# Last expert stage: first tile table over five images, two images' rows sent between tiles, final additions in halves; opening: index casts behind the norm

**Profiler page.** One profiled execution on the slowest core, in us unless ns is written; L12 is line 12 of the kernel. 1 busy time (PEld: TensorE's weight loads), 2 busy tenths in 40 slices (PEclk: granted clock), 3 DMA queues, 4 the chain that ended last, 5 costly groups with the idle time before them and its releaser, 6 DMA issues. The chain is left out here.

```text
span 2212.8 us, 44512 instructions
## 1 busy us (share of the span) xinstructions
PE 1774.9 (80%) x10980; PEld 1391.5 (63%) x10981; DVE 1546.8 (70%) x4832; ACT 1197.6 (54%) x2708; POOL 953.9 (43%) x953
## 2 busy tenths in 40 slices
PE   2588666898588888999895866797859999888986
PEld 2234566898344344899884434686657777687986
DVE  6998887689677777655776667557765777754564
ACT  4455776799233233777674333565664444454653
POOL 0000234444113443665442377777510446466664
PEclk9999766999699999999997877889969999989998
DMA  3002002232200010233341112235330002023373
GB/s 79 0 0 76 15 27 60 60 99 74 86 11 29 29 58 27 65 98 101 105 117 39 53 52 79 79 107 171 116 117 21 27 33 59 31 69 97 106 216 102
DMA packets 183598, 154.35 MB, mean 70 GB/s; under 512 B 40294, under 2 KB 162822, under 8 KB 183362
## 3 DMA queue, kind: packets, MB, share of 16 engines
q1 hardware_dynamic: 153410, 92.37, 15.6%
q0 software_dynamic: 29952, 59.26, 7.9%
HBM read 85.33 MB, written 68.79 MB: 70 GB/s over the span
## 5 line engine op out<-in xcount | busy, mean ns | idle before, releaser
L1706 POOL DMA_INDIRECT returned<-rows_second_choice x488 | 506.9, 1039 | 370.7 <-DVE rows_second_choice L1631 151.7
L1492 PE MATMUL psum<-rows_first_choice 128*128 128x128 f32 x2816 | 387.3, 282 | 28.7 <-DVE rows_first_choice L1612 27.8
L1263 POOL DMA_INDIRECT dispatched<-rows_first_choice,slot x192 | 191.5, 998 | 487.1 <-DVE rows_second_choice L1159 434.9
L1492 PEld LDWEIGHTS psum<-rows_first_choice 128*128 128x128 f32 x2816 | 352.0, 196 | 38.0 <-DVE rows_first_choice L1612 36.7
L1502 PE MATMUL psum<-expert_weights,rows_first_choice 128*128 x2240 | 325.4, 284 | 28.3 <-DVE rows_second_choice L1628 11.8
L1502 PEld LDWEIGHTS psum<-expert_weights,rows_first_choice 128*128 128x128 f32 x2240 | 284.4, 195 | 41.7 <-issue 37.4
L1562 ACT ACTIVATE rows_first_choice<-psum,bias_columns 128x128 f32<-128x128 f32 x832 | 238.7, 374 | 106.9 <-PE psum L1492 105.3
L1263 POOL DMA_INDIRECT dispatched<-rows_second_choice,slot x192 | 187.6, 977 | 58.5 <-issue 58.2
L1263 POOL DMA_INDIRECT dispatched<-rows_first_choice,expert_weights x64 | 62.0, 969 | 267.2 <-DVE rows_first_choice L1157 249.9
L1545 ACT ACTIVATE rows_first_choice<-expert_weights 128x512 f32 x216 | 137.3, 636 | 40.2 <-issue 40.1
L1484 PE MATMUL psum<-identity,rows_second_choice 128*128 128x128 f32 x488 | 138.4, 285 | 16.2 <-DMA rows_second_choice<-dispatched 16.1
(11 more groups left out here) (416 smaller groups left out, 3814.3 us busy)
## 6 DMA issues: line engine op xcount, KB each, us to landing
rows_second_choice<-dispatched SPq DMA_DIRECT2D x488, 65.0 KB
rows_second_choice<-returned SPq DMA_DIRECT2D x10, 1024.0 KB, 5.5
returned<-rows_second_choice POOLq DMA_INDIRECT x488
expert_weights<-in_L_ffn_w SPq DMA_DIRECT2D x3, 2048.0 KB, 8.6
expert_weights<-returned SPq DMA_DIRECT2D x6, 1024.0 KB, 5.4
channel_major<-returned SPq DMA_DIRECT2D x6, 1024.0 KB, 5.7
residual<-in_x SPq DMA_DIRECT2D x8, 512.0 KB, 7.3
rows_second_choice<-returned SPq DMA_DIRECT2D x8, 512.0 KB, 4.0
```

Of the source, the lines that this page charges most:

```text
L1263: pool.indirect_dma_start(out=self.k.dispatched, out_offset=bass.IndirectOffsetOnAxis(ap=self.slot[:, b % 2, c, t:t + 1], axis=0), in_=sel ...
L1492: ins = pe.matmul(k.ps[:, self.PSH + u % 2, j * P:(j + 1) * P], self.wc[:, u % 2, j * P:(j + 1) * P], self.xt[:, u % 2, :], start=True, st ...
L1706: pool.indirect_dma_start(out=k.returned[0:N * self.K, :], out_offset=bass.IndirectOffsetOnAxis(ap=self.rt[:, u, C:C + 1].bitcast(I32), ax ...
```

**Timings so far.**

| | us |
|---|---|
| median of three runs | 2220.1 |
| profiled execution, its own time | 2214.52 |
| its span | 2212.8 |
| PE busy | 1774.9 (80%) |
| DVE busy | 1546.8 (70%) |
| POOL busy | 953.9 (43%) |
| load of one input image (512 KB), issue to landing | 7.3 |
| load of one returned image (1 MB), issue to landing, median | 5.7 |
| last result of the last stage leaves GpSimd | 2198.38 |
| last first-layer products of the last stage start on PE | 2193.42 |

**Computes.**

```python
logits = jnp.einsum('bsd,de->bse', x, gate_w) + gate_b          # 16 experts
probs = jax.nn.softmax(logits, axis=-1)
top_probs, top_idx = jax.lax.top_k(probs, 2)
top_probs = top_probs / jnp.sum(top_probs, axis=-1, keepdims=True)
dispatch = jnp.sum(jax.nn.one_hot(top_idx, n_experts, dtype=x.dtype) * top_probs[..., None], axis=-2)
h1 = jnp.einsum('bsd,edh->bseh', x, w1)
h2 = jnp.einsum('bsd,edh->bseh', x, w2)
hidden = jax.nn.silu(h1) * h2
expert_out = jnp.einsum('bseh,eho->bseo', hidden, w3)
return jnp.einsum('bseo,bse->bso', expert_out, dispatch)
...
x = x + _L0_conv_ref(_ln_c(x), ...)      # the opening normalises x for this
...
t = t + _L3_ffn_ref(_ln_t(t), ...)       # the last stage adds this and stores
```

**Change tried.** In `opening`, DVE runs the norm of the input first and casts four index tables made by GpSimd behind it. In the last layer the first table is drawn up from five images (64 tiles in place of 48); the rows of image 6 are no longer sent before the tiles but in the tile loop, two transfers at every second tile from tile 0, and those of image 7 two at every fourth tile from tile 16 (before: two at every tile from tile 12). In layer 1 the rows of image 7 go at every second tile in place of every one. In the last stage each addition is cut in two halves, each at a tile step of its own, and the steps of loads, additions and stores are set later.

```diff
@@ opening
-            dve.wait_ge(s_set.h, 7)
+            norm.vector(dve)
             dve.wait_ge(s_made.h, 8)
             dve.tensor_copy(k.rank[:], int_rank[:])
             dve.tensor_copy(k.region[:], int_region[:])
             dve.tensor_copy(k.partition[:], int_part[:])
             dve.tensor_copy(k.tile_no[:], int_tile[:])
-            norm.vector(dve)
@@ LastStage
-    LOAD_AFTER = (96, 98, 100, 102, 112, 128)
+    LOAD_AFTER = (112, 114, 116, 118, 120, 128)
     COMPLETE = 128
-    ADD_AT = (88, 91, 94, 97, 104, 120, 136)
-    STORE_AFTER = (108, 111, 114, 117, 124, 140)
+    ADD_AT = (104, 108, 112, 116, 120, 126, 138)
+    STORE_AFTER = (122, 126, 130, 134, 138, 142)
...
-    def add(self, dve, b, c):
+    def add(self, dve, b, c, h):
+        half = slice(h * TPB // 2, (h + 1) * TPB // 2)
         if c == 0:
             dve.wait_ge(self.s_each[b].h, self.s_each[b].base + 16)
         else:
-            dve.wait_ge(self.s_add.h, 2 * b + c)
-        xs = self.k.x[:, b * TPB:(b + 1) * TPB, :]
-        dve.tensor_tensor(xs, xs, self.rooms[b % len(self.rooms)][:, :, c * C:(c + 1) * C],
+            dve.wait_ge(self.s_add.h, 4 * b + 1 + h)
+        xs = self.k.x[:, b * TPB:(b + 1) * TPB, :][:, half]
+        dve.tensor_tensor(xs, xs, self.rooms[b % len(self.rooms)][:, half, c * C:(c + 1) * C],
                           ALU.add).then_inc(self.s_add.h, 1)
 
     def vector_step(self, dve, t):
         for b, s in enumerate(self.ADD_AT):
             for c in range(2):
-                if t == s + c:
-                    self.add(dve, b, c)
+                for h in range(2):
+                    if t == s + 2 * c + h:
+                        self.add(dve, b, c, h)
@@ Router, Experts
-FIRST_IMAGES = 4
-LATER = B - FIRST_IMAGES + 1
+FIRST_IMAGES = (4, 4, 4, 5)
+HELD_FROM = (7, 7, 7, 6)
...
     def send_most(self, pool):
-        for b in range(B - 1):
+        for b in range(HELD_FROM[self.layer]):
             self.send(pool, b)
...
-    dict(pe=(0, 4, 5, 7), dve=(0, 2, 6, 8, 9), act=(2, 4, 7), send=8),
-    dict(pe=(0, 4, 5, 8), dve=(0, 2, 6, 9, 10), act=(2, 4, 7), send=9),
-    dict(pe=(0, 6, 8, 12), dve=(0, 3, 9, 13, 14), act=(3, 6, 10), send=12),
-    dict(pe=(0, 6, 8, 12), dve=(0, 3, 9, 13, 14), act=(3, 6, 10), send=12),
+    dict(pe=(0, 4, 5, 7), dve=(0, 2, 6, 8, 9), act=(2, 4, 7), send={7: (8, 1)}),
+    dict(pe=(0, 4, 5, 8), dve=(0, 2, 6, 9, 10), act=(2, 4, 7), send={7: (9, 2)}),
+    dict(pe=(0, 6, 8, 12), dve=(0, 3, 9, 13, 14), act=(3, 6, 10), send={7: (12, 1)}),
+    dict(pe=(0, 6, 8, 12), dve=(0, 3, 9, 13, 14), act=(3, 6, 10), send={6: (0, 2), 7: (16, 4)}),
...
         for t in range(T):
             u = t % RING
-            if t == start:
-                route.slots_known(pool, B - 1)
-                pool.wait_ge(*route.sent(B - 2, (B - 1) % 2))
-            if 0 <= t - start < TPB:
-                route.send_tile(pool, B - 1, t - start)
+            for b, (start, every) in held.items():
+                if t == start:
+                    route.slots_known(pool, b)
+                    pool.wait_ge(*route.sent(b - 1, b % 2))
+                n = t - start
+                if 0 <= n < TPB * every and n % every == 0:
+                    route.send_tile(pool, b, n // every)
             pool.wait_ge(*self.when("y_guarded" if self.guard else "y_read", t + 1))
```

**After the run.** New time over old: 0.9835, so faster.

The changed kernel took 2180.6 us, the median of four runs (2177.24 to 2184.11 us), against 2218.0 us for the kernel before beside it: ratio 0.9835, 95% interval 0.9807 to 0.9863, which is 36.6 us less (30 to 43 us).

What follows compares the result with a forecast made beforehand. The prediction took DVE's queue to bound the opening, GpSimd's queue the middle of the last expert stage, and mostly DVE's waits for returned images the tail. Gains of 4.8 + 5 + 8 = 17.8 us gave 2202 us, range 2188 to 2213 us.

Steps and rivals of the forecast that it cites:

- Opening: Kernel start: DVE's statistics begin when the first image lands, 7.3 us after issue, not at 13.24 us; gain 4.8 us.
- Middle: Last expert stage: GpSimd's queue binds; filled idle time and 16 more tiles start tile 64 near 2054 us; gain 5 us.
- Tail: Last additions: later, half-size additions save 8 us of some 15 us of waits, mostly DVE waiting for a returned image.
- The rival: Last stage: five 1 MB loads within eight tiles delay tile rows and DVE 20 us, near 2228 us; slower: chance 0.05.

**Why the prediction was wrong: the direction was right, the size by half.**

The forecast was 2202 us, in a range of 2188 to 2213 us, and the kernel took 2180.6 us. The forecast gain was 17.8 us, the sum of 4.8 us in the opening, 5 us in the middle of the last expert stage and 8 us among the last additions. The change gave 36.6 us (30 to 43 us by its interval). In the two traces, which lie 30.4 us apart, the three terms are 7.7, 13.4 and 9.1 us. The main cause of the outcome is the middle of the last stage: the spread-out sends of image 7 together with the first table of five images gave 13.4 us there.

**Opening: right mechanism, the term too small.** The prediction let DVE start with the first image, and took for its landing the 7.3 us that the profile before gives for the image loads. In that trace only the last two of the eight loads have a landing (view of the tile `residual` before, up to 20 us):

```profile
DMA to landing us min/median/max: 7.2/7.3/7.4
```

In the changed kernel's trace the first load landed after 4.2 us, the second after 5.5 us and the last two after 8.2 and 8.3 us; the first five had been issued within some 4 us. DVE started at 4.99 us in place of 13.24 us, and 7.9 us reached the first send of layer 0. With the opening alone the kernel took 2210.2 us, ratio 0.996 (0.9945 to 0.9975), which is 8.9 us less (5.5 to 12.2 us): by the timed runs nothing later took it back.

**Middle: the step that failed.** The prediction held that the length of GpSimd's queue binds, noted that the change removes none of its operations, and let the gain come from the idle time before the first result; by that count tile 64 would start near 2054 us, 5 us sooner. It started at 2035.93 us. Two things in the step were wrong. A 48th result near 2045 us, with 80 operations of 1.29 us up to it, has the first of them near 1942 us, where the early sends end in the kernel before; without most of image 6's sends ahead of it the first result left at 1923.78 us, as soon as DVE had scaled it, and the 48th at 2027.78 us. And the count hides the order within the queue, which is what counts. Here are GpSimd's timelines, before and after, at tiles 16 to 19:

```profile
1983.65 1.00 POOL L1706 DMA_INDIRECT returned<-rows_second_choice  x1 [0.30 <-issue]
1984.95 0.96 POOL L1263 DMA_INDIRECT dispatched<-rows_first_choice,slot  x1 [0.31 <-issue]
1986.22 0.95 POOL L1263 DMA_INDIRECT dispatched<-rows_second_choice,slot  x1 [0.30 <-issue]
1987.48 1.00 POOL L1706 DMA_INDIRECT returned<-rows_second_choice  x1 [0.30 <-DVE rows_second_choice L1628]
...
1991.31 1.00 POOL L1706 DMA_INDIRECT returned<-rows_second_choice  x1 [0.30 <-issue]
```

```profile
1969.89 0.99 POOL L1711 DMA_INDIRECT returned<-rows_second_choice  x1 [0.30 <-issue]
1971.19 1.00 POOL L1711 DMA_INDIRECT returned<-rows_second_choice  x1 [0.30 <-issue]
1972.50 0.99 POOL L1711 DMA_INDIRECT returned<-rows_second_choice  x1 [0.30 <-issue]
1973.79 0.98 POOL L1711 DMA_INDIRECT returned<-rows_second_choice  x1 [0.30 <-issue]
```

A tile's rows are fetched when the result 16 tiles before is out. Before, results 12 to 19 left every 3.83 us, as two sends stood between any two, while PE works off a tile in 1.5 us; the fetches from tile 28 on waited for them, and so did the fetches of tiles 32 to 47, between which SyncE lays a pad (about 2.2 us for such a pair, slower than PE). SyncE's timeline shows where these pairs began, before and after (L928 and L931 lay the pads):

```profile
1987.70 0.37 SPq L928 DMA_DIRECT2D dispatched<-pad_rows  x1
1991.56 0.34 SPq L1446 DMA_DIRECT2D rows_second_choice<-dispatched  x1
...
1994.86 0.36 SPq L928 DMA_DIRECT2D dispatched<-pad_rows  x1
1999.24 0.33 SPq L1446 DMA_DIRECT2D rows_second_choice<-dispatched  x1
```

```profile
1973.42 0.37 SPq L931 DMA_DIRECT2D dispatched<-pad_rows  x1
```

They began 14.3 us earlier, of which the earlier start of the stage explains 7.7 us, and then ran without the two stops that stand in the lines before. PE, which needs them later, hardly saw them any more: tiles 28 to 48 took 33.4 us instead of 46.5 us.

The runs bear this out. With image 7's sends dense again and all else changed, tile 64 came 133.2 us after tile 0, where the changed kernel needs 120.8 us and the kernel before 134.2 us: nearly the whole gain was gone. Yet the same 80 operations ran, and the 48th result left 108.4 us after the scaling of tile 0, where the changed kernel has 104.6 us. With image 6's sends put ahead of the tiles again and image 7's left spread, tile 64 came after 121.0 us: filling GpSimd's idle time and letting the first results out early, where the prediction saw the gain, is worth nothing within the stage. By the time of the whole kernel (ratio 0.9855, 0.9839 to 0.9872) this last point can't be told, only by the stage.

The larger first table, on which the prediction did count, is the other half. With the table of four images and the spread sends, SyncE stood 14.4 us for the last send of image 7, and tile 64 came after 140.0 us, later than in the kernel before. With the larger table and the old sends it came after 128.9 us, 5.3 us sooner than before. Alone the table gains some us and the spread sends lose; only together do they reach 120.8 us: the table gives the slow sends 16 more tiles in which nobody waits for them.

**Tail: right size, half the reason wrong.** The forecast was 8 us, the traces show 9.1 us. But the 8 us were about half of an estimated 15 us of waits, and no row was named for that share, so the close number is in part luck. The prediction called most of those 15 us waits of DVE for a returned image. The view of who waited for whom, on DVE in the last stage, before and then after (us in total, times, longest):

```profile
DVE residual L775 <- DMA channel_major<-returned: 11.4, 3, 9.8
DVE residual L775 <- DMA rows_second_choice<-returned: 2.7, 2, 1.5
```

```profile
DVE residual L775 <- DMA channel_major<-returned: 11.3, 2, 9.7
```

In each kernel the longest, 9.8 and 9.7 us, is the very last image, behind all tiles. Without it DVE waited 4.3 us before and 1.6 us after, so these waits give at most 2.7 us of the 9.1 us. More came from work: two whole additions of 1.22 us for an image, each in a tile step of 1.5 us that has no room for it (two additions in neighbouring steps began at 2099.56 and 2101.49 us, 1.93 us apart). With whole additions at the new steps the tiles from 84 to 140 took 94.5 us, with halves 89.3 us: the size is worth 5.2 us, and the new steps the other 3.9 us against the kernel before (98.4 us).

The additions also hold up GpSimd. Before, a scatter begun within a whole addition took 1.71 us, after, within a half, 1.18 us, against 0.98 us alone. The Trainium skill, page "SBUF — State Buffer", section "Who interferes with whom", says that a DVE instruction with two inputs in SBUF contends with a GpSimd instruction that reads SBUF, through a port that both share, and that the one which issues second is blocked until the first is done. The trace agrees: with whole additions one ran from 2104.66 to 2105.88 us, and the scatter begun within it, at 2105.03 us, ended 0.86 us after the addition; with halves one ran from 2104.32 to 2105.00 us, and the scatter begun at 2104.68 us ended 0.86 us after it too. Nothing shows that this cost time: from tile 84 to 140 with whole additions GpSimd stood idle 28.4 us, in 53 places, until DVE had a result.

**The rival** was that five loads of 1 MB within eight tiles would hold up the tile rows and DVE by another 20 us and end near 2228 us (20 us on top of the forecast would be 2222 us). The first load did take 6.41 us, but PE was busy for 86.9 of the 89.3 us from tile 84 to 140, and never waited for rows there.

What stays open: the timed gain is 6 us above that of the two traces, of which the changed kernel's lies 3.5 us above the median of its runs and the other 3.5 us below its own, so scatter alone can explain it. But the change also slows the sends of image 7 in layer 1, for which the prediction had no term, and no run changed them alone. In the five runs that kept the new opening and these sends and varied only the last layer, tile 0 of the last stage is scaled 9.8 to 13.5 us sooner than before, with the opening alone 4.8 us sooner. So layer 1 may be worth some us; that is not shown.

**What to carry to other kernels.**

Where a ring couples a fetch to the result that frees its place, look up when each result leaves, not how many operations the queue holds: two foreign operations between two results were enough here to set the pace of everything a ring's length later, though the queue's total was the same. Spread such operations at the rate that the loop leaves free, and enlarge whatever stands between their end and those who wait for it: here the spread without the larger table lost time. Look up which loads a median stands on: the first load of a burst can land sooner than the median of the burst, and an addition that does not fit a step's slack costs time even when its data has long been there.

**What the runs showed of the hardware that was not expected.**

- Of eight loads of 512 KB issued one after the other the first landed 4.2 us after issue, the second 5.5 us and the last two 8.2 and 8.3 us (changed kernel).
- GpSimd's indirect scatter of 128 rows, begun within a whole addition of DVE, took 1.71 us instead of 0.98 us; within a half 1.18 us. An addition begun within a scatter was not held up: in the kernel before one begun at 2105.76 us, beside a scatter begun at 2105.53 us, took its 1.23 us.
- After TensorE had stood still for 15.4 us, with the four-image table, the granted clock was 0.50 from 2028 to 2033 us, and eight first-layer products took 1.92 us instead of 1.06 us.
- GpSimd's first operation in the opening, which waits only for DVE's first four memsets (done at 1.5 us), started at 11.25 us before and at 13.12 us after, with 12.21 us where the opening alone was changed. TensorE's first transposes wait for it in the changed kernel (14.68 us). From the second batch on TensorE waits for DVE again (1.83 us before 20.18 us), so it cost little here; no run shows why it starts so late.
